# Attention on TensorE by pairs of heads in twos, with a strict turn of stores and loads of the weight blocks

**Profile.** The page is one execution under the profiler, slowest core; times in us unless marked ns, Lnnn a source line. Parts: engine busy times, 40 slices in busy tenths (PEclk is TensorE's granted clock), DMA queues, the critical chain, the costliest instruction groups (busy, mean ns, idle before and its releaser), DMA issues. The chain is left out here.

```text
span 748.2 us, 15682 instructions
## 1 busy us (share of the span) xinstructions
PE 691.8 (92%) x4459; PEld 542.6 (73%) x4460; DVE 452.7 (61%) x1695; ACT 372.7 (50%) x1096; POOL 431.2 (58%) x540
## 2 busy tenths in 40 slices
PE   8889989858999999987899998999999999999996
PEld 4479966647999999974666666676666654699985
DVE  1824476674222222326887898898999846256646
ACT  4556622243222222226776666676767535677711
POOL 1077417705554864246867597888897645066650
PEclk9999999957999999999999999899999999999998
DMA  9736634525999697223999999887978785365538
GB/s 330 308 100 191 159 110 146 150 90 187 395 319 327 219 316 219 95 85 123 315 319 326 345 312 340 267 290 254 317 256 302 252 265 211 97 174 172 166 120 295
DMA packets 100571, 173.28 MB, mean 232 GB/s; under 512 B 11152, under 2 KB 73744, under 8 KB 99472
## 3 DMA queue, kind: packets, MB, share of 16 engines
q1 hardware_dynamic: 78064, 115.32, 45.8%
q0 software_dynamic: 10944, 30.03, 12.6%
q10 hardware_dynamic: 11488, 27.04, 10.6%
HBM read 111.73 MB, written 60.62 MB: 230 GB/s over the span
## 5 line engine op out<-in xcount | busy, mean ns | idle before, releaser
L1770 ACT ACTIVATE work<-work 128x129 f32<-128x129 f32 (+1 forms) x256 | 114.4, 448 | 76.7 <-DVE work L1907 75.6
L1932 DVE STREAM_TRANSPOSE region_bd<-work 128x384 f32<-128x384 f32 x128 | 73.1, 571 | 16.5 <-DMA c_blocks<-region_bd 10.3
L1516 PE MATMUL psY<-work,region_ac 128*128 128x256 f32 x256 | 70.9, 400 | 3.8 <-ACT work L1764 3.8
L2228 POOL TENSOR_TENSOR work<-region_bd,region_ac 128x386 f32<-128x386 f32 x64 | 59.6, 939 | 20.9 <-DVE work L1907 12.4
L2228 POOL TENSOR_TENSOR work<-work,region_ac 128x386 f32<-128x386 f32 x64 | 59.6, 941 | 19.8 <-DVE work L1907 10.3
L1409 POOL DMA_INDIRECT d_pairs<-work,home x47 | 47.7, 1014 | 40.3 <-DVE home_f L1161 23.8
L1398 POOL DMA_INDIRECT b_pairs<-work,home x39 | 38.1, 976 | 55.4 <-DVE work L1105 53.7
L1554 PE MATMUL psM<-region_ac,work 128*128 128x256 f32 x256 | 67.8, 388 | 0.0
L1079 ACT ACTIVATE work<-work 128x512 f32<-128x512 f32 x39 | 24.6, 630 | 83.0 <-DVE work L1098 83.0
L1543 PE MATMUL psL<-region_bd,work 128*64 128x256 f32 (+1 forms) x512 | 56.4, 341 | 7.8 <-DMA region_bd<-c_blocks 4.6
L1390 POOL DMA_INDIRECT work<-in_x,inv x39 | 37.2, 953 | 44.9 <-DVE inv L1318 33.3
(11 more groups left out here) (390 smaller groups left out, 1599.9 us busy)
## 6 DMA issues: line engine op xcount, KB each, us to landing
c_blocks<-region_bd SPq DMA_DIRECT2D x64, 512.0 KB, 4.4
region_bd<-c_blocks SPq DMA_DIRECT2D x64, 512.0 KB, 5.3
region_bd<-in_b_w ACTq DMA_DIRECT2D x37, 512.0 KB, 4.9
work<-d_rows SPq DMA_DIRECT2D x47, 132.0 KB, 2.3
a_slots<-work SPq DMA_DIRECT2D x19, 256.0 KB, 2.3
region_bd<-in_b_w SPq DMA_DIRECT2D x1, 4096.0 KB, 16.2
work<-b_pairs ACTq DMA_DIRECT2D x12, 256.0 KB
region_bd<-in_d_w SPq DMA_DIRECT2D x12, 256.0 KB, 5.8
```

Source lines behind the costliest of these rows:

```text
L1516: last = pe.matmul(psY[:, 0:SEQ], c_wq[:, c, j * P:(j + 1) * P], c_xnT[:, odd, c, :], start=(c == 0), stop=(c == KD - 1))
L1770: nc.scalar.activation(c_p[:, j % 2, o, a:z], c_sc[:, o, a:z], ACT.Exp, scale=-1.0, bias=c_min[:, o, i:i + 1], accum_out=c_sum[:, j % 2, o ...
L1932: nc.vector.transpose(out=c_x1[:, p % 2, :, (QT + 1) * o:(QT + 1) * (o + 1), :].rearrange("p b i q -> p i b q"), in_=c_p[:, j % 2, o, 1:1 ...
L2228: pool.tensor_tensor(c_bm[:, 2 * (j % 2) + o, :], c_mp[b % 2], c_bias[:, 2 * j + o, :], ALU.subtract).then_inc(C.bm_ready, 1)
```

**Timings so far.**

| what | us |
|---|---|
| median of 3 runs | 748.06 (747.65 to 748.53) |
| time of the profiled execution | 749.99 |
| its span | 748.2 |
| TensorE (PE) busy | 691.8 (92%) |
| VectorE (DVE) busy | 452.7 (61%) |
| ScalarE (ACT) busy | 372.7 (50%) |
| GpSimd (POOL) busy | 431.2 (58%) |
| sums over the values (L1543), first to last | from 354.0 to 615.0 |

**Task.**

```python
xn = layernorm(x, g_in)                        # 256 x 256
q = (xn @ Wq) -> 16 heads of 64, times 64 ** -0.5
k, v = xn @ Wkv                                # one head of keys and values for all 16
k, v = cat([null_k, k]), cat([null_v, v])      # 257 keys
sim = q @ k.T + cat([null_bias, attn_bias])    # causal, and masked by key
attn = softmax(sim)
z = layernorm((attn @ v) @ Wo, g_out)          # 1024 -> 256
logits = z @ gate_w.T                          # routing: 2 of 16 experts
x = x + experts(z) + shared_expert(z)
```

**Modification.**

- TensorE goes through the pairs by twos: scores of two pairs, sums of two pairs, output products of two pairs, queries of two pairs. Output products come one group behind their sums; the second group of a batch also makes its own, behind the queries, and the third makes none.
- Scores are made two and three pairs ahead of the group's first pair; queries of two pairs lie in the two halves of psY and are scaled by one ScalarE instruction.
- The sums of two pairs lie in one bank, and one VectorE instruction multiplies both; c_oT holds two buffers of two pairs.
- The blocks have four buffers ahead of the store instead of two. The load of pair p is issued behind the store of pair p + 2. The two new ones take the room of experts 8 to 11, so that the weights of experts 8 to 15 are loaded behind attention, those of 12 to 15 before.
- Logits and counts of the routing move in the order of TensorE and VectorE, each behind a wait until the scores of the bank they share were read; the variances of both layer norms gain their epsilon on GpSimd instead of VectorE; rows, keys, values and mask of the next batch move by a few pairs.

```diff
...
...
...
...
@@ -1511,9 +1516,9 @@
 
             if j == 0:
                 pe.wait_ge(C.xnT_ready, 2 * b + 2)
-            wait(pe, C.qr_ready, k)
+            wait(pe, C.qr_ready, k if k < 2 else k - k % 2)
             for c in range(KD):
-                last = pe.matmul(psY[:, 0:SEQ], c_wq[:, c, j * P:(j + 1) * P], c_xnT[:, odd, c, :],
+                last = pe.matmul(psY[:, (k % 2) * SEQ:(k % 2 + 1) * SEQ], c_wq[:, c, j * P:(j + 1) * P], c_xnT[:, odd, c, :],
                                  start=(c == 0), stop=(c == KD - 1))
             last.then_inc(C.qr_mm, 1)
 
@@ -1536,11 +1541,12 @@
             wait_dma(pe, C.blocks_loaded, 0, p)
             if j == 0:
                 pe.wait_ge(C.v_ready, b + 1)
-            wait(pe, C.o_ready, p)
+            wait(pe, C.o_ready, p - p % 2)
+            sums = psL[:, :].rearrange("p (i r a q) -> p i r a q", i=QT, r=2, q=32)[:, :, p % 2, :, :]
             weights = c_x2[p % 4][:, :, 0:2 * (QT + 1), :].rearrange("p a (o i) q -> p o i a q", o=2)
-            for n, queries, blocks in ((0, slice(0, SEQ), slice(0, QT)), (1, slice(P, SEQ), slice(QT, QT + 1))):
+            for n, queries, blocks in ((0, slice(0, QT), slice(0, QT)), (1, slice(1, QT), slice(QT, QT + 1))):
                 for o in range(2):
-                    last = pe.matmul(psL[DH * o:DH * o + DH, queries].rearrange("p (i a q) -> p i a q", a=4, q=32),
+                    last = pe.matmul(sums[DH * o:DH * o + DH, queries, :, :],
                                      c_v[:, b % 2, n, :], weights[:, o, blocks, :, :], start=(n == 0), stop=(n == 1))
             last.then_inc(C.pv_mm, 1)
 
@@ -1551,9 +1557,15 @@
             if j == 0:
                 wait(pe, C.out_raw, 2 * b)
             for i in range(QT):
-                last = pe.matmul(psM[:, i * DIM:(i + 1) * DIM], c_oT[:, p % 3, i * P:(i + 1) * P], c_wo[:, j, :],
+                last = pe.matmul(psM[:, i * DIM:(i + 1) * DIM], c_oT[:, p // 2 % 2, i, p % 2, :], c_wo[:, j, :],
                                  start=(j == 0 and i == 0), stop=(j == NPAIR - 1), skip_group_check=True)
             last.then_inc(C.wo_mm, 1)
+
+        def pe_outs(pe, x):
+
+            for p in (x, x + 1):
+                if p >= 0:
+                    pe_out(pe, p, p % NPAIR, p // NPAIR)
 
         def pe_rows(pe, b):
             pe.wait_ge(C.xn_ready, 2 * b + 2)
@@ -1649,46 +1661,54 @@
             pe_z_tables(pe)
             pe_shared_halves(pe, 11, 14)
 
+        def pe_route_bank(pe, a):
+
+            pe.wait_ge(C.score_ready, 2 * a + 6)
+
         def pe_batch(pe, b, odd, first, last):
-            for j in range(NPAIR):
-                p = 8 * b + j
-                s = p - LAG
-                if not (last and j == NPAIR - 1):
-                    pe_scores(pe, p + 1, (j + 1) % NPAIR, b + (j + 1) // NPAIR)
-                if s >= 0:
-                    pe_sum(pe, s, s % NPAIR, s // NPAIR)
-                if j == 5 and last:
+            pairs = NPAIR * BATCH
+            for k in range(NPAIR // 2):
+                a = NPAIR * b + 2 * k
+                x = a - LAG
+                for p in (a + 2, a + 3):
+                    if p < pairs:
+                        pe_scores(pe, p, p % NPAIR, p // NPAIR)
+                for s in (x, x + 1):
+                    if s >= 0:
+                        pe_sum(pe, s, s % NPAIR, s // NPAIR)
+                if k != 2:
+                    pe_outs(pe, x - 2)
+                if k == 0 and b >= 2:
+                    pe_z_turn(pe, b - 2)
+                if k == 1 and not first and not last:
+                    pe_rows(pe, b + 1)
+                if k == 2 and first:
+                    pe_kv(pe, b + 1, 1 - odd)
+                if k == 3 and not last:
+                    pe_v_turn(pe, b + 1)
+                for p in (a + 4, a + 5):
+                    if p < pairs:
+                        pe_queries(pe, p, p % NPAIR, p // NPAIR % 2, p // NPAIR)
+                if k == 2 and last:
                     pe.wait_ge(D.weights_loaded, D.loads)
-                    pe.wait_ge(C.qr_ready, NPAIR * BATCH)
+                    pe.wait_ge(C.qr_ready, pairs)
                     pe_shared_halves(pe, 0, 1)
-                if j == 6:
-                    pe_out(pe, 8 * b, 0, b)
-                if j == 6 and last:
+                if k == 3 and last:
+                    pe_shared_halves(pe, 2, 3)
+                if k == 1:
+                    pe_outs(pe, x)
+                if k == 2 and last:
                     pe_shared_halves(pe, 1, 2)
-                if j == 7 and last:
-                    pe_shared_halves(pe, 2, 3)
-                if j == 1 and b >= 3 and not last:
-                    pe_z_counts(pe, b - 3, route_key)
-                if j == (1 if last else 2) and b >= 2:
-                    pe_z_turn(pe, b - 2)
-                if j == 3 and b >= 2 and not last:
+                if k == 0 and b >= 2:
+                    pe_route_bank(pe, a)
                     pe_z_logits(pe, b - 2, route_raw)
-                if j == 5 and last:
+                if k == 1 and first:
+                    pe_rows(pe, b + 1)
+                if k == 1 and not first and not last:
+                    pe_kv(pe, b + 1, 1 - odd)
+                if k == (1 if last else 3) and b >= 2:
+                    pe_route_bank(pe, a)
                     pe_z_counts(pe, b - 2, route_key)
-                if j == 5 and not last:
-                    pe_kv(pe, b + 1, 1 - odd)
-                if j == 7 and not last:
-                    pe_v_turn(pe, b + 1)
-                over = (j + 3) // NPAIR
-                if not (last and over):
-                    pe_queries(pe, p + 3, (j + 3) % NPAIR, (odd + over) % 2, b + over)
-                if j == 1 and last:
-                    pe_z_logits(pe, b - 2, route_raw)
-                    pe_z_counts(pe, b - 3, route_key)
-                if j == 4 and not last:
-                    pe_rows(pe, b + 1)
-                if s >= 1 and j != 5:
-                    pe_out(pe, s - 1, (s - 1) % NPAIR, (s - 1) // NPAIR)
 
         def batches(eng, batch):
 
...
@@ -1756,16 +1779,25 @@
             for dst, src in ((mask[:, 1:KEYS0], m[:, 0:P]), (mask[:, KEYS0:KEYS - 1], m)):
                 nc.scalar.activation(dst, src, ACT.Copy, scale=-HIDDEN_KEY, bias=HIDDEN_KEY).then_inc(C.mask_ready, 1)
 
-        def act_queries(act, k, j):
-
+        def act_first_queries(act, k):
 
             act.wait_ge(C.qr_mm, k + 1)
-            wait(act, C.s_mm, k - 1)
-            nc.scalar.mul(c_qr[:, j % 2, :], psY[:, 0:SEQ], -(float(DH) ** -0.5)).then_inc(C.qr_ready, 1)
+            nc.scalar.mul(c_qr[:, k, :], psY[:, k * SEQ:(k + 1) * SEQ], -(float(DH) ** -0.5)).then_inc(C.qr_ready, 1)
+
+        def act_queries(act, k):
+
+
+            act.wait_ge(C.qr_mm, k + 2)
+            act.wait_ge(C.s_mm, k)
+            nc.scalar.mul(c_qr_both, psY[:, :], -(float(DH) ** -0.5)).then_inc(C.qr_ready, 2)
+
+        def turned_after(p, n):
+
+            return 3 * p + n + 1
 
         def act_exp(act, p, j, o):
             act.wait_ge(C.score_ready, 2 * p + ORDER.index(o) + 1)
-            wait(act, C.blocks_turned, 3 * (p - 2) + ORDER.index(o) + 1)
+            wait(act, C.blocks_turned, turned_after(p - 2, ORDER.index(o)))
             for i, (a, z) in enumerate(((0, KEYS0), (KEYS0, KEYS))):
                 nc.scalar.activation(c_p[:, j % 2, o, a:z], c_sc[:, o, a:z], ACT.Exp, scale=-1.0,
                                      bias=c_min[:, o, i:i + 1], accum_out=c_sum[:, j % 2, o, i:i + 1]
@@ -1810,32 +1842,35 @@
             for j in range(NPAIR):
                 p = 8 * b + j
                 more = not (last and j == NPAIR - 1)
+                if first and j == 5:
+                    act_rowsT(act, b + 1, 1 - odd)
+                if j % 2 == 0 and p + 2 < NPAIR * BATCH:
+                    act_queries(act, p + 2)
+                if first and j == 6:
+                    act_keys(act, b + 1)
+                    act_values(act, b + 1)
+                if last and j in (6, 7):
+                    act_shared_halves(act, j - 6, j - 5)
                 if more:
                     act_exp(act, p + 1, j + 1, ORDER[0])
-                if j == (1 if last else 2) and b >= 2:
+                if j == 1 and b >= 2:
                     act_zT(act, b - 2)
-                if j == 5 and last:
-                    act_shared_halves(act, 0, 1)
-                if not (last and j + 3 >= NPAIR):
-                    act_queries(act, p + 3, j + 3)
+                if j == 3 and not first and not last:
+                    act_rowsT(act, b + 1, 1 - odd)
+                if j == 5 and not first and not last:
+                    act_keys(act, b + 1)
+                    act_values(act, b + 1)
                 if j == 7 and not first and not last:
                     act_out(act, b - 1)
-                if j == 6 and last:
-                    act_shared_halves(act, 1, 2)
                 if more:
```

(123 more changed lines are left out.)

10 lines of the change are left out of this document (removed).

**Outcome.** The edit cost 1.1% of the run time.

The changed kernel takes 756.49 us (median of 10 runs, 753.27 to 761.61) against 748.25 us (746.07 to 749.54) of the kernel before on the same chip: 1.0109 times, 95% interval 1.0082 to 1.0135. It is slower by about 8 us. The trace shows only 2.6 us of the loss (spans of 750.8 and 748.2 us): the profiled execution of the changed kernel took 752.5 us, less than any of its ten timed runs, and that of the kernel before 749.99 us, more than any of its ten.

The account below looks back on a forecast made before the run. TensorE was taken to set attention's pace, with DMA at 93% busy close behind. Of 13 us saved on TensorE, 9 us come off attention and 1 us is given back at the end: 740 us, range 731 to 752.

Parts of the forecast that it names:

- The saving on TensorE: In attention, fewer changes between kinds of product by going through pairs by twos: 0.2 us x 64 pairs = 13 us.
- if TensorE stays the limit: Condition on the 13 us in attention: TensorE, busy 37.7 of 40 us before, still sets the pace.
- The way to the other side: Attention: scores need both banks read, about 2 us of VectorE between; 19 us lost against 13 gained, 754 us; slower 0.24.
- The buffers: In attention, four block buffers instead of two remove VectorE's 9.3 us of store waits; sums' load waits, 6.6 us, may change.
- The end: End of attention: store, load, sum (4.3 + 4.8 + 0.9 us) stay and now wait for two pairs, about 1 us.
- The weights loaded late: Expert weights loaded behind attention, 2 MB for 1 MB, land before the experts start near 643 us.

**Why the prediction was wrong.**

The forecast was 740 us, faster by 8 us; the kernel became slower by 8 us.

**The saving on TensorE was sized about rightly, and it was no saving of time.** The prediction expected 0.2 us less of TensorE's time a pair, 13 us in all, as it goes less often from one kind of product to the next. The page has TensorE busy for 14.1 us less, 677.7 us for 691.8. At equal work, over six batches in the steady part, it is 11.1 us less, of which the clock is some 1.7 us; the rest over 48 pairs is 0.2 us a pair. In the kernel before, the work of one pair (scores, sums, queries, output products) took 3.59 us where nothing waited (506.71 to 510.30 us in its timeline), 7.18 us for two; two pairs by twos take 6.61 us where nothing waits (520.18 to 526.79 us with the queries first and the output products spread evenly). With one further change of kind put back in each of 29 groups, two scores and the sums took 3.17 us for 2.97, and the busy time of the kernel rose by 8.3 us, a part of it by a lower clock. The Trainium skill, page "TensorEngine Tiling (Array Packing)", section "Tiling Modes", states that a change of tiling mode drains TensorE. The trace agrees in kind: scores use 64 rows, sums 64 columns, the others the full array, and a change cost 0.2 us.

**The step that failed: "if TensorE stays the limit".** The forecast counted the saved busy time as saved time, because TensorE was busy for 37.7 of 40 us before, and put the waits of the new order at nothing. But a busy share says nothing of what a new order makes the engine wait for. The main cause of the slower time is that TensorE now waits for ScalarE's multiplication of the queries and for VectorE's reading of the scores, 21.0 us in all that the kernel before did not have. They ate the saving: over six batches it was busy for 11.1 us less and idle for 10.2 us more.

- *Queries, multiplication, scores.* Before, a pair's queries were made two steps ahead of its scores, and ScalarE multiplied them (0.36 us) while TensorE had other work. After, the queries of two pairs end many groups, the scores that need them begin the next, and one multiplication of 0.60 us lies between: 11.4 us of waits, 16 times. With the queries ahead of the output products, and nothing else, these waits halved (5.8 us) and the kernel took 751.67 us (1.0061 times the one before, for 1.0109; the intervals overlap a little). The Trainium skill, page "PSUM — Partial Sum Buffer", section "PSUM bank collisions raise a hardware error", says to keep two engines apart by bank and quadrant of 32 partitions, not by address. Both pairs' queries lie in one bank over all 128 partitions here, so by that rule ScalarE could not read the first half while TensorE writes the second; no run here tried it.
- *Long and short groups.* The second group of a batch makes four pairs' output products, the third none. VectorE runs dry behind the long one (it waits 7.8 us, 7 times, for the next scores) and has extra work in the short one, taking over a batch's results and their statistics (about 1.7 us). It is busy for 8.41 of 8.54 us there, and TensorE waits 1.6 us a batch for it to read a bank of scores, 9.6 us in six batches. With the output products spread evenly, and this extra work moved back by one pair with them, the wait fell to 3.5 us and the kernel took 750.50 us (1.0036). Which of the two parts did it was not run apart.
- Both edits gave 747.54 us, 1.0016 (0.9982 to 1.0050). The loss against the kernel before is gone. The waits for the multiplication fell to 2.9 us, but those for VectorE grew again to 12.5 us, now 15 short ones, so the coupling to VectorE is not gone.

**The way to the other side was the right kind, with a low chance.** The prediction named scores by twos that need both banks read, with about 2 us of VectorE between, priced at 754 us, and gave slower a chance of 0.24. The wait came, six times 1.6 us. But the work between was the taking over of the batch's results and their statistics, and not the routing steps, and the wait for ScalarE, the larger of the two, was not named at all: the diff shows it, in the place of the queries at the end of the group and the wait of one multiplication for both. That 754 us lies near the measured 756.5 is luck: it was reckoned from 16 waits of 1.2 us for VectorE, and there were six of 1.6 us.

**The buffers.** It was expected that four buffers end VectorE's waits for stores. They did: 10.3 us from 355 to 615 us are gone. No time came of it, as the same instruction now waits 14.8 us for ScalarE's exponentials, behind the joined multiplication in ScalarE's order. A wait removed on an engine that is itself released by another is not time gained. With the old turn of stores and loads put back the kernel took 754.08 us, 1.0104 (1.0058 to 1.0149) for 1.0109: the later loads are not the main cause, though four runs can't exclude a share of 3 us. VectorE was also expected to save 0.2 us a pair; its busy time fell by 5.9 us (446.8 for 452.7), 0.09 us a pair.

**The end.** One microsecond more was expected; from TensorE's last transposition of a batch's values to the first product of the last experts it is 73.7 us for 72.1, 1.6 us more. The weights loaded late caused no wait of their own that the trace names.

**What stays open.** Even with the queries ahead and the output products even, the 13 us do not come through. Over the six batches of the steady part that kernel is 7.8 us ahead of the kernel before (194.53 us for 202.35), but in the last batch, to the end of its output products, it loses 5.5 us of this again (51.2 us for 45.7). No run looked for the reason. In the steady part TensorE still waits 12.5 us, 15 times, for VectorE to read the bank of the second pair's scores. That two pairs' scores over two banks are the limit was not shown by a faster kernel: with the second scores alone put later in the group, these waits vanished, but ScalarE's multiplication and copies of the keys, which need these scores made, waited 27.9 us, and the kernel took 763.83 us. A third bank of scores or of queries was not tried, and neither was a lighter load on the DMA engines, which were 90% busy in that steady part. The moves of routing, layer norms and late weights were not put back one by one.

Of the 8 us, the profiled executions show 2.6. For the rest the runs point to TensorE's clock: its median was 0.963 over the runs of the changed kernel and 0.970 over 21 runs of the kernel before, and 0.007 of 750 us is 5 us, an estimate. That the new waits lower it is not shown. The traces of both kernels have one fall to half clock in steady attention, and the longer one is in the kernel before. And with the second pair's scores put behind the sums the median clock was 0.971, with the kernel still at 1.0080 times the one before.

**What to carry to other kernels.**

When work is put in batches on the engine that looks like the limit, write down for each product what must happen between its end and its first use, and what that engine has to do in the meantime; batching by twos halves the switches and also removes the work that hid the other engine's step. Price the new order by its shortest group and not by the mean. Keep the groups equally long, and put a product whose result another engine must process ahead of work that nobody waits for.

**What the runs showed of the hardware.**

A change of the kind of product on TensorE (64 rows, 64 columns, full array) cost 0.2 us in this float32 work at full clock: two scores and the sums took 3.17 us with one more change among them and 2.97 us without, and output products behind sums took 1.92 us where queries behind other products of the full array took 1.73 us. TensorE's clock fell to half behind waits of 0.74 and 1.61 us that lay close together, in one batch of the six that had them, and in the kernel before behind one wait of 2.24 us; the scores behind the fall ran at 1.66 us in place of 0.93.
